# Second-half projections moved into the prologue, and a wider placing of the expert steps, in an attention and mixture-of-experts layer

### Which function is being tuned?

```python
xn = layernorm(x)
q, k, v = heads(xn @ Wq.T), heads(xn @ Wk.T), heads(xn @ Wv.T)
scores = einsum('bhid,bhjd->bhij', q, k) / sqrt(16)
std_out = out_proj(softmax(where(mask, scores, neg)))
def splat_feats(x):                       # 8 splats for each head
    diff = x[..., None, :] - positions
    gauss = exp(-0.5 * sum(diff * diff, -1) / scales ** 2)
    return gauss, tanh(einsum('bhsnd,hnd->bhsn', diff, dirn))
splat = einsum(amp * qg, kg) + strength * einsum(amp * qg * qd, kg * kd)
gsa_out = out_proj(softmax(where(mask, scores + sensitivity * splat, neg)))
attn = (1 - blend) * std_out + blend * gsa_out

r = sqrt(softplus(xn @ gate_w.T))         # the gate
idx = top_k(r + gate_b, 2); w = r[idx] / sum(r[idx])
buf[e, pos] = xn rows                     # the first 128 pairs of each expert
y_e = (silu(buf @ W1.T) * (buf @ W3.T)) @ W2.T
shared = (silu(xn @ Ws1.T) * (xn @ Ws3.T)) @ Ws2.T
out = x + attn + sum_k w_k * y_pairs_k + shared
```

### Which lines change?

The second half's projections become tasks of the prologue (`proj1`), whose q and k are only copied out of PSUM; their squares are made later on ScalarE from the copy (`square`), in the places that the projections had. The gate's logits move behind the first half's features on TensorE, and the VectorE steps of the gate go behind the first maxima. Eight of the sixteen maxima of group 0's second query half (`PRE1`) are computed ahead of the first `std`, alternating with the projections, and the first `std` waits until ScalarE has emptied all prologue banks. The shift rows of group 0's first half are issued by ScalarE and not by SyncE. The steps of the experts no longer stand four places apart in one place of a pair: each group from 2 to 5 takes four experts, two in each twelve places, at 0, 2, 5, 6 and 5, 7, 9, 10; the shared expert takes groups 6 and 7 in the same manner.

```diff
-        PRO += [("proj", (s, tc)) for s in range(2) for tc in range(NC)] + [("par", m) for m in range(2)] + [("gate", 0)]
-        PRO += [("feat", (tc, w)) for tc in range(NC) for w in range(2)] + [("v", n) for n in range(NT // 2)]
+        PRO += [("proj", (s, tc)) for s in range(2) for tc in range(NC)] + [("par", m) for m in range(2)]
+        PRO += [("feat", (tc, w)) for tc in range(NC) for w in range(2)] + [("gate", 0)] + [("v", n) for n in range(NT // 2)]
+        PRO += [("proj1", (s, tc)) for s in range(2) for tc in range(NC)]
...
-        def chain(kinds, count, at):
-
-            return [(at + 4 * (n + step), (kind, n)) for step in range(3, -1, -1) for n in range(count) for kind in kinds[step:step + 1]]
+        def chain(steps, count, at):
+
+            return [(at + NSLOT * (n // 4) + 12 * (n // 2 % 2) + slot, (kind, n))
+                    for n in range(count) for kind, slot in steps[n % 2]]
+        SHARED = ((("sgu", 2), ("shT", 5), ("sy", 6)), (("sgu", 7), ("shT", 9), ("sy", 10)))
+        EXPERT = ((("xT", 0), ("gu", 2), ("hT", 5), ("y", 6)), (("xT", 5), ("gu", 7), ("hT", 9), ("y", 10)))
...
-        first_rest = [(n // 3, ("pre", t)) for n, t in enumerate(max1)] + [(6, ("pre", ("shift", 1)))]
-        first_maxima = spread_late(max0, 7, 11) + [(13, ("shift", 0))] + spread_late(max1, 11, 21) + [(22, ("shift", 1))]
+        LATER = 8
+        first_rest = [(n // 2, ("pre", t)) for n, t in enumerate(max1[LATER:])] + [(4, ("pre", ("shift", 1)))]
+        first_maxima = spread_late(max0, 5, 9) + [(12, ("shift", 0))] + spread_late(max1, 10, 20) + [(22, ("shift", 1))]
...
-        HALF = [(26, ("proj1", (0, 0))), (27, ("proj1", (0, 1))), (30, ("proj1", (1, 0))), (31, ("proj1", (1, 1))),
-                (30, ("p0", 4)), (34, ("p0", 5)),
+        HALF = [(26, ("square", 0)), (28, ("square", 1)), (31, ("p0", 4)), (34, ("p0", 5)),
...
-        S_ROUTE, S_EXPERT, S_SHARED, S_ADD = (10, 36), 52, 116, 140
+        S_ROUTE, S_EXPERT, S_SHARED, S_ADD = (10, 36), 2 * NSLOT, 6 * NSLOT, 6 * NSLOT + 12
...
-        sequence = [(-1, t) for t in PRE0]
+        sequence = [(-1, t) for t in PRE0 + PRE1]
...
+        def shift_rows(eng, g, ic, to):
+            eng.wait_ge(aux_free, place(g, ("shift", ic))[2])
+            for h in range(GH):
+                eng.dma_start(qs[KR:KS, to % QB, h, ic * CH:(ic + 1) * CH],
+                              mT[h * 2 * TC:(h + 1) * 2 * TC, ic, :]).then_inc(shift_in[ic], 16)
...
-            shift_rows(-1, 0, 0)
             sp.wait_ge(zeros_out, 16)
             sp.wait_ge(gaps_ready, 1)
             load_feature_row(sp, 0, 0, N_F - 1, f_in[0])
...
-            act.wait_ge(gate_dve, 1)
-            A(g_[2][:, :, :], g_[1][:, :, :], ACT.Exp, scale=-1.0).then_inc(gate_act, 1)
             evacuate(("feat", (0, 0)))
...
                 evacuate(("v", n))
+            act.wait_ge(gate_dve, 1)
+            A(g_[2][:, :, :], g_[1][:, :, :], ACT.Exp, scale=-1.0).then_inc(gate_act, 1)
+            shift_rows(act, -1, 0, 0)
+            evacuate(("proj1", (0, 0)))
             act.wait_ge(gate_dve, 2)
             A(g_[4][:, :, :], g_[3][:, :, :], ACT.Ln).then_inc(gate_act, 1)
+            evacuate(("proj1", (0, 1)))
+            evacuate(("proj1", (1, 0)))
             act.wait_ge(gate_dve, 3)
             A(g_[10][:, :, :], g_[11][:, :, :], ACT.Sqrt).then_inc(gate_act, 1)
+            evacuate(("proj1", (1, 1)))
...
                 elif kind == "feat":
-                    pe.wait_ge(pro_dve, 2)
+                    pe.wait_ge(pro_dve, 1)
...
-            for n in range(len(PRO)):
+            n_v, n_p = PRO.index(("v", 0)), PRO.index(("proj1", (0, 0)))
+            for n in range(n_v + 2):
                 prologue(n)
...
-            for t in PRE0:
+            for n, t in enumerate(PRE0):
+                if n in (AB, 2 * AB - 1):
+                    prologue(n_v + 2 + n // 4)
                 aux(-1, t, 0)
+            for n, t in enumerate(PRE1):
+                aux(-1, t, 0)
+                if n % 2:
+                    prologue(n_p + n // 2)
             pe.wait_ge(pro_dve, N_DVE)
+            pe.wait_ge(pro_act, N_ACT)
...
-            rest_of(0)
-            gate()
+            rest_of(1)
             third_of(0)
-            rest_of(1)
-            plus_one()
             third_of(1)
             product(0)
...
-            for t in PRE0:
+            for t in max0:
+                aux(-1, t)
+            gate()
+            aux(-1, ("shift", 0))
+            for t in PRE1[0:2]:
+                aux(-1, t)
+            plus_one()
+            for t in PRE1[2:5]:
                 aux(-1, t)
             softplus()
+            for t in PRE1[5:]:
+                aux(-1, t)
```

More of the change, by code:

```diff
@@ L187, in bass_splat_attention_moe_layer @@
         PRO = [("xnT", (k, tq)) for tq in range(NC) for k in range(KD)]
-        PRO += [("proj", (s, tc)) for s in range(2) for tc in range(NC)] + [("par", m) for m in range(2)] + [("gate", 0)]
-        PRO += [("feat", (tc, w)) for tc in range(NC) for w in range(2)] + [("v", n) for n in range(NT // 2)]
-        EMPTIES = {"xnT": "act", "par": "dve", "gate": "dve", "proj": "act", "feat": "act", "v": "v"}
+        PRO += [("proj", (s, tc)) for s in range(2) for tc in range(NC)] + [("par", m) for m in range(2)]
+        PRO += [("feat", (tc, w)) for tc in range(NC) for w in range(2)] + [("gate", 0)] + [("v", n) for n in range(NT // 2)]
+        PRO += [("proj1", (s, tc)) for s in range(2) for tc in range(NC)]
+        EMPTIES = {"xnT": "act", "par": "dve", "gate": "dve", "proj": "act", "feat": "act", "v": "v", "proj1": "act"}
         PB = 5
@@ L260, in bass_splat_attention_moe_layer @@
                 (48, ("rest", 6)), (49, ("rest", 7)), (50, ("p1", 6)), (51, ("p1", 7)), (52, ("third", 6)), (53, ("third", 7))]
-        S_ROUTE, S_EXPERT, S_SHARED, S_ADD = (10, 36), 52, 116, 140
+        S_ROUTE, S_EXPERT, S_SHARED, S_ADD = (10, 36), 2 * NSLOT, 6 * NSLOT, 6 * NSLOT + 12
         OWN_AT = (0, 3)
         long = HALF + spread([("route", k) for k in range(ROUTE)], *S_ROUTE)
-        long += chain(("xT", "gu", "hT", "y"), E, S_EXPERT)
-        long += [(at, t) for at, t in chain(("-", "sgu", "shT", "sy"), NT, S_SHARED) if t[0] != "-"]
+        long += chain(EXPERT, E, S_EXPERT)
+        long += chain(SHARED, NT, S_SHARED)
         long += spread([("add", (k, n)) for n in range(NT) for k in range(2)], S_ADD, 7 * NSLOT + 12)
@@ L284, in bass_splat_attention_moe_layer @@
         PRE0 = max0 + [("shift", 0)]
+        PRE1 = max1[0:LATER]
         AB = 3
@@ L287, in bass_splat_attention_moe_layer @@
         OWN_E = next(e for e in range(E) if AT["xT", e] >= OWN_AT[1] * NSLOT)
-        UNBANKED = ("add", "route", "p0", "p1", "rest", "third", "product")
+        UNBANKED = ("add", "route", "square", "p0", "p1", "rest", "third", "product")
         CUM = 4
-        sequence = [(-1, t) for t in PRE0]
+        sequence = [(-1, t) for t in PRE0 + PRE1]
         for g in range(NG):
@@ L300, in bass_splat_attention_moe_layer @@
         DONE_BY = [sum(gg <= g for gg, _ in sequence) for g in range(NG)]
-        HALVES = ("proj1", "feat1")
         freed = []
         for n, (_, t) in enumerate(sequence):
-            by_act = t[0] in HALVES
-            freed.append((half_free if by_act else aux_free, 1 + sum((u[0] in HALVES) == by_act for _, u in sequence[:n])))
+            by_act = t[0] == "feat1"
+            freed.append((half_free if by_act else aux_free, 1 + sum((u[0] == "feat1") == by_act for _, u in sequence[:n])))
         TANH = [t for _, t in sequence if t[0] in ("gu", "sgu")]
@@ L452, in _ @@
             pool.wait_ge(pro_full, len(PRO))
-            pool.wait_ge(aux_full, full_of(("proj1", (1, 1))))
             for e in range(E):
@@ L491, in _ @@
             sp.dma_start(xn_d.rearrange("(n p) d -> p n d", p=P), xn).then_inc(xn_out, 16)
[L493 to L497, removed]
             for j in range(N_QK):
@@ L523, in _ @@
                         if kind == "shift":
-                            shift_rows(g, a, g + 1)
+                            shift_rows(sp, g, a, g + 1)
                         elif kind == "pre" and a[0] == "shift":
-                            shift_rows(-1, a[1], 0)
+                            shift_rows(sp, -1, a[1], 0)
                         elif kind == "y":
@@ L570, in _, with from_proj @@
             A(EG_, GG, ACT.Exp, scale=-1.0).then_inc(par_exp, 1)
-            def from_proj(m, s, tc, b, done):
+            def from_proj(m, s, tc, b):
                 cols = slice(tc * CH, (tc + 1) * CH)
-                A(sq[m][:, s, cols], b, ACT.Square).then_inc(squares, 1)
-                A(qk_half[m][:, s, cols], b, ACT.Copy).then_inc(done, 1)
+                if m == 0:
+                    A(sq[m][:, s, cols], b, ACT.Square).then_inc(squares, 1)
+                elif (s, tc) == (0, 0):
+                    act.wait_ge(xn_out, 16)
+                A(qk_half[m][:, s, cols], b, ACT.Copy).then_inc(pro_act, 1)
```

(32 more changed lines are left out.)

### Where does the old version spend its time?

How to read it: one execution, slowest core, us unless ns; L and a number is a source line. 1 busy time by engine, 2 the same in 40 slices (tenths; PEclk the granted TensorE clock), 3 DMA queues, 4 the chain that set the end, 5 groups by cost and what they waited for, 6 DMA issues and landing times.

```text
span 386.4 us, 6170 instructions
## 1 busy us (share of the span) xinstructions
PE 330.2 (85%) x2176; PEld 170.0 (44%) x2176; DVE 235.4 (61%) x624; ACT 192.1 (50%) x278; POOL 58.5 (15%) x78
## 2 busy tenths in 40 slices
PE   0999456787999878999999999899999999999974
PEld 0675232333543333445545455445544455434443
DVE  4758726398663787753774665555676567855223
ACT  1757732354675883633444443354364353667530
POOL 6300000000047522101100111000000770000000
PEclk9978859699999998999999999999999999999997
DMA  7322344303223644335654465635235244000011
GB/s 227 117 42 44 57 81 69 67 5 55 42 43 50 144 92 94 71 104 138 169 135 124 133 184 128 155 90 143 53 62 84 82 125 97 0 3 0 3 54 54
DMA packets 25923, 33.03 MB, mean 85 GB/s; under 512 B 5185, under 2 KB 18689, under 8 KB 25889
## 3 DMA queue, kind: packets, MB, share of 16 engines
q1 hardware_dynamic: 23617, 28.32, 32.3%
q0 software_dynamic: 2128, 4.22, 4.1%
q10 hardware_dynamic: 144, 0.06, 0.2%
HBM read 15.62 MB, written 4.28 MB: 51 GB/s over the span
## 4 chain that ended last, share of the span: by engine, by line
PE 65%; SPq 10%; ACT 10%; DVE 7%; DMA 5%; issue 3%; DVEq 0%
PE ps L849 16%; PE ps L820 8%; PE ps L777 7%; ACT arena_p L651 6%; PE ps L786 6%; PE ps L747 5%; PE ps L832 5%; PE ps L675 4%; PE ps L685 3%; SPq L351 3%; SPq L348 3%; DMA arena_o<-in_w_dram 3%; PE ps L805 2%; SPq L336 2%; PE ps L790 2%
## 5 line engine op out<-in xcount | busy, mean ns | idle before, releaser
L651 ACT ACTIVATE arena_p<-ps 128x1024 f32<-128x1024 f32 (+1 forms) x192 | 145.6, 812 | 62.3 <-PE ps L832 31.5
L1131 DVE TENSOR_REDUCE mx<-ps 128x1 f32<-128x512 f32 (+3 forms) x160 | 87.9, 589 | 24.8 <-PE ps L747 19.5
L849 PE MATMUL ps<-arena_p,v_full 128*32 128x512 f32 (+3 forms) x768 | 73.5, 501 | 0.6 <-ACT arena_p L651 0.6
L820 PE MATMUL ps<-stage 98*128 98x512 bf16 (+1 forms) x192 | 52.1, 338 | 16.3 <-DMA stage<-mT 10.5
L747 PE MATMUL ps<-stage 96*128 96x512 bf16 (+3 forms) x160 | 50.5, 353 | 6.2 <-DVE mx L1131 2.5
L656 ACT ACTIVATE small<-ps 128x176 f32<-128x176 f32 x24 | 7.6, 317 | 91.9 <-PE ps L777 91.9
L832 PE MATMUL ps<-stage 98*128 98x512 bf16 (+1 forms) x192 | 47.7, 334 | 6.3 <-ACT arena_p L651 6.0
L849 PEld LDWEIGHTS ps<-arena_p,v_full 128*32 128x32 f32 x768 | 20.4, 111 | 35.8 <-issue 30.9
L820 PEld LDWEIGHTS ps<-stage 98*128 98x128 bf16 x192 | 18.1, 100 | 33.7 <-issue 11.6
L444 POOL DMA_INDIRECT ids_scratch<-tok,sidx x16 | 16.5, 1033 | 99.3 <-DVE sidx L1080 94.8
L436 POOL DMA_INDIRECT wt<-xn_scratch,ids_sb x16 | 15.2, 949 | 87.2 <-PE ps L769 83.4
(11 more groups left out here) (196 smaller groups left out, 406.4 us busy)
## 6 DMA issues: line engine op xcount, KB each, us to landing
w_sb<-in_w_dram SPq DMA_DIRECT2D x16, 352.0 KB
stage<-split SPq DMA_DIRECT2D x48, 96.0 KB, 2.8
stage<-split SPq DMA_DIRECT2D x96, 32.0 KB, 2.4
stage<-split SPq DMA_DIRECT2D x48, 64.0 KB, 2.5
arena_o<-in_w_dram SPq DMA_DIRECT2D x16, 176.0 KB
ye_scratch<-wt SPq DMA_DIRECT2D x16, 128.0 KB, 1.8
stage<-split SPq DMA_DIRECT2D x32, 48.0 KB
acc<-in_x_dram SPq DMA_DIRECT2D x2, 512.0 KB, 4.9
```

The costliest lines, as they stand in the source:

```text
L651: A(to, ps[:, 1 + 2 * s:3 + 2 * s, off:CH], ACT.Exp, scale=SCALE).then_inc(done, 1)
L820: ins = M(b[:, off:CH], ks[:, pr, h, (jb + s) * P:(jb + s + 1) * P], qs[:, pr, h, ic * CH + off:(ic + 1) * CH], start=True, stop=not diag)
L849: ins = M(ps[c:c + 2 * HD, 0, off:CH], v_full[:, jb + s, g * GH + h, :], of, start=jb + s == 0, stop=end)
L1131: V.reduce_max(mx[:, it // TC, h, it % TC, pc:pc + 1], b[:, 0:n1 - n0], AX.X).then_inc(aux_free, 1)
```

### How long did it take before?

| what | value |
|---|---|
| median of three runs | 387.72 us |
| the profiled execution's own time | 388.14 us |
| its span | 386.4 us |
| TensorE (PE) busy | 330.2 us (85%) |
| VectorE (DVE) busy | 235.4 us (61%) |
| ScalarE (ACT) busy | 192.1 us (50%) |
| GpSimd (POOL) busy | 58.5 us (15%) |
| mean granted TensorE clock | 0.955 of full speed |

### Did it help?

Run time went down by 2.6%.

The changed kernel takes 377.7 us (median of four runs, 377.2 to 377.92) against 388.0 us; the ratio is 0.9737 (95% interval 0.9695 to 0.9778). Its profiled execution took 377.2 us, with a span of 375.4 us.

The account below looks back on a forecast made before the run. TensorE was taken to bound the kernel once the groups run, and to wait ahead of that. The sum was 387.7 - 8 (earlier second-half scores) - 5 (projections), with 0 for the experts: about 375 us, expected 370 to 383.

Parts of the forecast that it names:

- the first mechanism: Ahead of the second query half's plain scores: TensorE waits 3.94 us for shift rows, behind 2.00 us for maxima; the change shortens this.
- The earlier second half: Group 0, scores of the second query half, starting at 70.45 us before: an earlier start was counted as 8 us gained.
- the time between the two starts of plain scores: Group 0, first to second query half: 18.2 us before, about 10 forecast without the waiting and some 3 us of maxima.
- The first plain scores: End of the prologue: their start hardly moves, about 52 us again, as ScalarE must empty four more banks and finish the gate.
- the feature rows: Prologue: SyncE starts its rows about 4 us earlier, as the gate's 4.58 us of matmuls no longer precede the features.
- The projections: Second half's projections moved to the prologue's idle stretch: 16 matmuls of 0.598 us, 7.6 us in all, 5 counted after some return.
- The experts' places: Experts' steps spread over the groups: small gaps filled against possible waits for VectorE's copy, 0 us net, within 3 either way.
- The strongest way to a slower kernel: Copies waited for between adjacent places, about 0.6 us each, bring back some 15 us: 390 us; chance of slower 0.06.

### Why was the prediction right, and which of its terms were off?

The forecast was 375 us within 370 to 383, made of 8 us from an earlier start of the second query half's scores, 5 us from moving the projections of q and k of the second eight heads into the prologue, and nothing from the experts' new places; 377.7 us was measured, 10.3 us less than before and not 13. Direction, range and the first mechanism came true. The sizes did not: the first term was too small, the second too large, the third not nothing, and that their sum came within 3 us is in part luck.

The main cause of the outcome is the part ahead of group 2, the third of the eight groups of two heads: with eight row maxima computed ahead of the first scores, and the rows of maxima that these scores need sent earlier, the scores of the second query half start 7.4 us earlier. With the experts' old places put back, the changed prologue alone takes 374.4 us against 387.9 us before, a gain of 13.5 us. With the eight early maxima alone put back into the group, the kernel takes 384.4 us, 6.7 us more than the changed one.

**The earlier second half: right in kind, too small in the sum.** The prediction said that TensorE waits for the shift rows (the turned maxima that are copied into the stage) ahead of these scores, and that the change shortens this. The scores moved from 70.45 us to 63.09 us, 7.4 us for the 8 forecast, and the time between the two starts of plain scores fell from 18.2 to 10.5 us, where about 10 was said. With the early maxima put back, they start at 68.26 us and group 0 is 5.2 us longer. The first plain scores stayed at 52 us, as said.

But what the kernel gained by this part is more than 8 us. With the projections and the experts back in their old places, and only the early maxima, the gate behind the features and the shift rows sent by ScalarE left of the change, it took 376.3 us against 389.7 us of the kernel before beside it, 13.4 us less. There the first scores come 2.0 us earlier, and group 0 takes 34.0 us for 43.5: TensorE waits 6.1 us in it for 10.5, and its mean granted clock is 0.94 for 0.87. Without the 2.0 us, which the projections take back, this part is worth some 11 us where 8 were counted.

What ends the prologue is no longer a transfer, though. The timeline of ScalarE in the changed kernel shows it: TensorE is done with its projections near 51.9 us, and the last bank was emptied only at 52.5 us, behind the gate's root with its table load.

```profile
50.26 1.28 ACT L650 ACT_TABLE_LOAD   x1
51.55 0.31 ACT L650 ACTIVATE w_sb<-g_last 128x128 f32<-128x128 f32 x1
51.91 0.60 ACT L580 ACTIVATE xx<-ps 128x512 f32<-128x512 f32 x1
```

Two smaller parts were taken from the trace and not run alone. SyncE starts on the feature rows at 31.03 us and not 37.13, where about 4 us were forecast: TensorE starts the features 4.3 us earlier, as the gate no longer stands ahead of them, and the rest goes with the clock, granted at 0.50 from 25 to 30 us in the kernel before and at 1.00 in the changed one. The second shift rows were issued at 60.66 us, as soon as VectorE had copied them (60.42 to 60.63 us); before, they were copied by 66.76 us and stood in the queue until 68.01 us. The rows of SyncE, before and changed:

```profile
68.01 1.37 SPq L496 DMA_DIRECT2D stage<-mT  x2
```

```profile
60.66 1.35 SPq L361 DMA_DIRECT2D stage<-mT  x2
```

**The projections: the sum's mis-sized term.** It counted 5 us, from 16 matmuls of 0.598 us less some return. Putting them back in group 1, with the experts in their old places, cost 1.9 us. They do cost group 1 4.5 us there (41.3 us for 36.8, both at a clock of 1.00), but they leave the prologue, which then ends 2.0 us earlier: the gap that they fill was not free, since ScalarE must empty four more banks before the first scores. The rest lies in the later groups, where single executions differ by this much.

**The experts' places: zero was too kind, and what was weighed was not what mattered.** The forecast set small gaps filled against copies waited for between adjacent places, and these two were there: TensorE's waits for exponentials in groups 2 to 7 fell from 8.7 us to 1.1 us, and its wait for the copy of the turned hidden rows rose to 5.9 us, nine times and at most 1.4 us. Before, and changed:

```profile
PE ps L832 <- ACT arena_p L651: 5.2, 15, 0.6
PE ps L820 <- ACT arena_p L651: 2.9, 8, 0.8
...
PE ps L849 <- ACT arena_p L651: 0.6, 1, 0.6
```

```profile
PE ps L799 <- DVE small L1176: 5.9, 9, 1.4
...
PE ps L833 <- ACT arena_p L665: 1.1, 2, 0.8
```

The strongest way to a slower kernel, 15 us of such waits, did not come. But the forecast left out that the first expert moved from place 52 to place 48 (a group has 24 places, so this is the start of group 2), and that the kernel now reaches that place 11.7 us earlier, while the rows come by a chain of their own on GpSimd. The timeline of GpSimd in the changed kernel:

```profile
99.85 1.07 POOL L454 DMA_INDIRECT ids_scratch<-tok,sidx  x1 [83.98 <-DVE sidx L1102]
...
119.37 0.97 POOL L454 DMA_INDIRECT ids_scratch<-tok,sidx  x1 [0.30 <-issue]
126.50 1.22 POOL L459 DMA_DIRECT2D ids_sb<-ids_scratch  x1 [6.17 <-DMA ids_scratch<-tok,sidx]
131.11 1.00 POOL L446 DMA_INDIRECT wt<-xn_scratch,ids_sb  x1 [3.39 <-DMA ids_sb<-ids_scratch]
```

From the end of the last routing step at 99 us to the turned rows at 134.1 us it is 35 us, which did not get shorter with the attention: from the last routing step to the issue of the first gather it is 32.1 us here and was 33.3 us before. It is made of sixteen scatters 1.27 us apart, 6.2 us until the last has landed, 4.3 us for the ids to come back, and the gather. TensorE waited 6.2 us for it. With the rows of the first two experts taken by token numbers known from the start (which gives these two experts other rows), and all other work as it was, the wait is gone and the kernel takes 367.6 us; the group in question shrinks from 47.6 to 39.7 us. From group 2 to the end it is then 241.9 us, against 248.0 us with the old places: the new places are worth about 6 us, and the late rows take 8 us in the traces (10 by the medians, where two of the four executions had a higher clock).

What the new places cost as they are is less sure than the medians make it look. These say 3.3 us beside the changed prologue, and 3.6 us alone in the kernel before (391.5 us). In the traces the stretch from group 2 to the end, the only one with expert steps, differs by 0.7 us and by 2.1 us; the other 3.1 and 2.2 us lie ahead of it, where in groups 0 and 1 the same matmuls were busy 2.95 and 2.3 us longer at a lower granted clock (0.93 for 0.98, and 0.90 for 0.93). So the cost is between about 1 us, if only that stretch is counted, and 3.5 us; which part of it is the clock of single executions stays open.

The last scatter ends at 120.34 us in the profile, and what waits for it goes on at 126.50 us. The Trainium skill (Perfetto Trace Analysis, "DMA Instruction — SWDGE (GPSIMD)") says that the end which the profile gives for a transfer issued by GpSimd is that of writing its descriptors, not of moving the data, and this trace agrees.

The 6.2 us are not what such a scatter takes by itself. In the kernel before, the first thirteen scatters landed 2.5 us after their issue (median) and the last three 7.3 us, as the two views of the DMA issues, 110 to 127 us and from 127.5 us, show:

```profile
ids_scratch<-tok,sidx POOLq DMA_INDIRECT x13, 2.5
```

```profile
ids_scratch<-tok,sidx POOLq DMA_INDIRECT x3, 7.3
```

Between them, at 127.41 us, SyncE begins to issue the first experts' weights, six transfers of 1.6 MB in all. With the old places put back under the changed prologue the weights begin at 112.55 us, and there it is eleven scatters with 3.3 us and five with 6.6: the step goes with the weights and not with the number of scatters queued. In the changed kernel the weights begin at 115.74 us. Later weights were not run, so that they are the cause, and what they would give back, is not shown.

The gather of the first rows takes 2.86 us in the changed kernel, 131.11 us to 133.97 us by the chain of waits. The Trainium skill (DMA: Bandwidth & Descriptors, "Anatomy of one DMA — SWDGE (gpsimd) path") gives about 2.0 us of fixed cost for one such transfer. The gather and the scatters ahead of the weights are near it; those behind the weights are not, and there the measurement decides.

What stays open too is what an earlier routing would give. Moving the routing steps six places earlier was tried and gave 376.0 us, no clear difference: group 0 grew by 4.4 us, and the scatters began only 0.8 us earlier.

### What carries over to other kernels?

When a stretch is shortened by some 12 us, list the chains that do not pass through it (here routing, scatter, ids, gather: 35 us) and see where they now end against their first user; that user should be placed by the arrival, not by evenness. A gap that waits for a transfer can take other work, but price the other engine that has to empty the banks too: 4.5 us of relief in the loop came with 2.0 us at the gap's end. Two parts that ship in one change can have opposite signs, and each part alone, from both ends (-13.5 and +3.3, +3.6 alone), shows it. Then look where in the traces such a difference lies: 3.1 of 3.8 us lay ahead of the first step that the edit had moved. And a sum that comes out is no proof of its terms: here gains of 8, 5 and 0 us were forecast, and the parts gave some 11, 2 and -1 to -3.5.

### What did the runs show of the hardware?

The same stretch of the same program took 34.4 us at a mean granted clock of 0.90 in one execution (group 0, changed kernel) and 32.9 us at 0.95 in another (the changed kernel with the first two experts' rows taken by known numbers), and four of the feature matmuls of group 1 took 1.92 us in the changed kernel (103.43 us) and 1.03 us in the kernel before. After the wait of 6.2 us the granted clock was at the lower of its two levels, 1.2 GHz for 2.4: the two turns of line 782 took 0.66 us behind the wait and 0.38 us at 143.67 us. With the wait gone the group was 7.9 us shorter: a wait of 6.2 us cost more than itself.

```profile
143.67 0.38 PE L782 MATMUL ps<-ident,wt 128*128 128x128 f32 x2
```

Differences of 1 to 3 us between two traces are therefore not read here as causes, unless they lie where the edit acts and at the same clock.

Small transfers of GpSimd landed 2.5 to 3.3 us after their issue (medians) ahead of SyncE's 1.6 MB of weights and 6.6 to 7.6 us behind them, in the traces of three kernels.
